# Two graph layers on one core: more tiles are left to the last stage, and VectorE adds the identity

### What is the reference?

```python
# x: (8192, 128), adj: (8192, 8192), all float32
neigh = adj @ x                                        # layer 0
l0    = x @ W_self.T + neigh @ W_neigh.T + b0
x1    = layernorm(x + l0)
A_t   = adj + eye(8192)                                # layer 1
d     = where(A_t.sum(1) > 0, A_t.sum(1) ** -0.5, 0)
hw    = x1 @ W1.T + b1
out   = layernorm(x1 + relu((d[:, None] * A_t * d[None, :]) @ hw))
```

### What was edited?

Rows 12 to 15 of layer 0 take no L tiles, and columns 8 to 15 of all rows become X tiles: 36 L and 100 X tiles in place of 87 and 49, still 392 in all. A row of the last stage has 1 to 8 tiles. The order of the rows in that stage is another. VectorE adds the identity on all sixteen diagonal tiles, and `add_own_g` is gone. All partial sums of the L tiles are in DRAM before row 12 begins, so they are read back with one signal instead of four.

```diff
+REST = NB // 2
+
 def late_tiles(row):
     s, r = divmod(row, SB)
-    end = NB - SB + 1 if row > NB - SB else SB * s
-    return [[("L", SB * u + r, j) for j in range(max(SB * u + r, SB * (s - 1)), end)] for u in range(s)]
+    if SB * s > REST:
+        return []
+    return [[("L", SB * u + r, j) for j in range(max(SB * u + r, SB * (s - 1)), SB * s)] for u in range(s)]
...
-    if not late:
+    if row < SB:
...
-ROW_AT = [0, 4, 8, 1, 5, 9, 15, 2, 6, 14, 10, 3, 13, 7, 11, 12]
+ROW_AT = [0, 4, 8, 15, 1, 5, 14, 9, 2, 13, 6, 11, 3, 10, 7, 12]
...
 def first_column(row):
-    return max(row, NB - SB + (row % SB > 0))
+    return max(row, REST)
 
 def last_steps():
     rows = [[("X", i, j) for j in range(first_column(i), NB)] for i in ROW_AT]
-    a, b, c, d = rows[:4]
-    head = a[:-1] + b[:-1] + c[:-2] + a[-1:] + c[-2:-1] + b[-1:] + d[:1] + c[-1:] + d[1:]
-    return head + [step for row in rows[4:] for step in row]
+    a, b = rows[:2]
+    return a[:-1] + b[:-1] + a[-1:] + b[-1:] + [step for row in rows[2:] for step in row]
...
-DIAGONAL = [t for t, (kind, i, j) in enumerate(STEPS) if kind == "L" and i == j]
+DIAGONAL = [t for t, (kind, i, j) in enumerate(STEPS) if kind in "LX" and i == j]
...
                 if k == 0:
-                    dve.wait_ge(s_lowback, 16 * (NB - NB // SB))
+                    dve.wait_ge(s_lowback, 16 * (NB - 1))
                 elif row == NB - 1:
                     dve.wait_ge(s_lowlast, 16)
-                elif row % SB == SB - 1:
-                    dve.wait_ge(s_lowfull[row // SB], 16)
...
-            def add_own_g(bank, row):
-                for c in range(KC):
-                    for part in (g_lo, g_hi):
-                        nc.tensor.matmul(bank[:, c * P:(c + 1) * P], part[:, row, c, :], ident_r[:, :],
-                                         start=False, stop=False)
...
                 high(bank, t, g_hi[:, col, :, :], g_lo[:, col, :, :], first).then_inc(s_hifree, 1)
-                if row == col:
-                    add_own_g(bank, row)
                 pe.wait_ge(s_lo, t + 1)
```

More of the change, by code:

```diff
@@ L156, in two_layers @@
         ident = sb("ident", [P, P])
-        ident_r = sb("ident_r", [P, P], fp32r)
         not_last = sb("not_last", [P, 1])
@@ L223, in two_layers @@
         s_lowback, s_lowlast = sem("low_back"), sem("last_low_back")
-        s_lowfull = [sem(f"full_low{u}_back") for u in range(NB // SB - 1)]
         s_acc, s_pj, s_relu = sem("row_sum_ready"), sem("row_projected"), sem("relu_ready")
@@ L420, in prepare_self @@
                 nc.vector.tensor_tensor(b0_col[:, :], b0_col[:, :], ident[:, LAST:P], ALU.add)
-                nc.vector.tensor_copy(ident_r[:, :], ident[:, :])
                 step_done(nc.vector.memset(ws_t[:, LAST:F], 0.0), 2)
@@ L677, in x1_back_in, with low_back_in @@
                                ).then_inc(s_x1back, 16)
-            def low_back_in(t, col, groups, signal):
+            def low_back_in(t, col, signal):
                 pool.wait_ge(s_lofree, t + 1)
-                pool.wait_ge(s_latest, 16 * groups)
+                pool.wait_ge(s_latest, 16 * len(GROUPS))
                 if col >= 1:
@@ L713, in _ @@
             held = [(t, col) for t, (kind, row, col) in enumerate(STEPS) if row == NB - 1 and kind in "FD"]
-            held_by = {col: t for t, col in held}
-            full = {SB * u + SB - 1: len(GROUPS) - NB // SB + 2 + u for u in range(NB // SB - 1)}
             for t in range(COUNT + 9):
@@ L733, in _ @@
                         x1_back_in(at, col)
[L734 to L738, removed]
+                        low_back_in(at, col, s_lowback)
                 if t == END0[NB - 1] + 4:
-                    low_back_in(END0[NB - 1], NB - 1, len(GROUPS), s_lowlast)
+                    low_back_in(END0[NB - 1], NB - 1, s_lowlast)
                 if t == COUNT + 3:
```

### What does the profiler show before the change?

The page is one execution under the profiler, slowest core; times in us unless marked ns, Lnnn a source line. Parts: engine busy times, 40 slices in busy tenths (PEclk is TensorE's granted clock), DMA queues, the critical chain, the costliest instruction groups (busy, mean ns, idle before and its releaser), DMA issues.

```text
span 1467.6 us, 16459 instructions
## 1 busy us (share of the span) xinstructions
PE 1458.0 (99%) x6552; PEld 1201.2 (82%) x6552; DVE 1020.5 (70%) x897; ACT 833.5 (57%) x601; POOL 280.7 (19%) x268
## 2 busy tenths in 40 slices
PE   9999999999999999999999999999999999999998
PEld 7888888888888888888888888888888888888887
DVE  6888778677675866657574575575565655759998
ACT  5666656556464645545453554554454444547897
POOL 0022102021120201002020020020020022133977
PEclk9999999999999999999999999999999999999999
DMA  9999999888887888878686787787887778989995
GB/s 360 385 373 366 334 345 333 311 324 305 302 307 282 302 303 259 324 265 319 231 298 248 241 321 269 254 312 265 268 286 270 259 270 331 395 276 395 352 368 197
DMA packets 71501, 447.79 MB, mean 305 GB/s; under 512 B 8656, under 2 KB 9808, under 8 KB 21376
## 3 DMA queue, kind: packets, MB, share of 16 engines
q1 hardware_dynamic: 60128, 415.72, 77.0%
q0 software_dynamic: 11024, 30.88, 6.9%
q10 hardware_dynamic: 272, 0.13, 0.0%
HBM read 427.82 MB, written 18.61 MB: 304 GB/s over the span
## 4 chain that ended last, share of the span: by engine, by line
PE 95%; DVE 2%; DMA 1%; issue 1%; ACT 0%; POOL 0%; POOLq 0%; SPq 0%; DVEq 0%
PE acc L770 34%; PE acc L776 17%; PE own L770 16%; PE late L770 11%; PE own L776 8%; PE late L776 5%; DMA raw<-tiles 1%; PE acc L790 1%; DVE a_lo L454 1%; DVE g_lo L454 1%; PE late L812 1%; PE ps_tr L798 0%; PE late L763 0%; PE acc L755 0%; DVE stats L470 0%
## 5 line engine op out<-in xcount | busy, mean ns | idle before, releaser
L454 DVE TENSOR_TENSOR a_lo<-raw,a_hi 128x2048 fp32r<-128x2048 f32 x359 | 820.9, 2289 | 420.4 <-ACT a_hi L286 419.0
L286 ACT ACTIVATE a_hi<-raw 128x2048 fp32r<-128x2048 f32 x359 | 688.1, 1918 | 554.4 <-PE own L770 321.6
L770 PE MATMUL acc<-a_hi,z_lo 128*128 128x512 f32 x1008 | 398.5, 395 | 0.3 <-ACT a_hi L286 0.2
L770 PE MATMUL acc<-a_hi,z_hi 128*128 128x512 f32 x1008 | 392.7, 390 | 0.0
L776 PE MATMUL acc<-a_lo,z_hi 128*128 128x512 f32 x1012 | 271.9, 390 | 0.4 <-DVE a_lo L454 0.2
L776 PEld LDWEIGHTS acc<-a_lo,z_hi 128*128 128x128 f32 x1012 | 189.1, 188 | 42.6 <-DVE a_lo L454 3.6
L770 PEld LDWEIGHTS acc<-a_hi,z_lo 128*128 128x128 f32 x1008 | 189.3, 188 | 41.2 <-issue 2.8
L770 PEld LDWEIGHTS acc<-a_hi,z_hi 128*128 128x128 f32 x1008 | 189.3, 188 | 40.3 <-issue 1.9
L770 PE MATMUL own<-a_hi,g_lo 128*128 128x512 f32 x492 | 191.6, 389 | 0.0
L770 PE MATMUL own<-a_hi,g_hi 128*128 128x512 f32 x492 | 191.4, 389 | 0.0
L770 PE MATMUL late<-a_hi,g_lo 128*128 128x512 f32 x332 | 132.2, 398 | 0.0
(11 more groups left out here) (186 smaller groups left out, 1053.1 us busy)
## 6 DMA issues: line engine op xcount, KB each, us to landing
raw<-tiles SPq DMA_DIRECT2D x391, 1024.0 KB, 6.1
low_spill<-raw POOLq DMA_DIRECT2D x24, 256.0 KB, 6.0
wide<-x_t POOLq DMA_DIRECT2D x16, 256.0 KB, 6.5
x_spill<-x POOLq DMA_DIRECT2D x16, 256.0 KB, 5.4
z_lo<-low_spill POOLq DMA_DIRECT2D x16, 256.0 KB, 8.8
low_spill<-low_own POOLq DMA_DIRECT2D x15, 256.0 KB, 5.3
z_hi<-x_spill POOLq DMA_DIRECT2D x15, 256.0 KB, 7.4
h<-x_t SPq DMA_DIRECT2D x4, 256.0 KB, 10.9
```

The lines of the kernel that those rows point to most:

```text
L286: nc.scalar.activation(a_hi_at[t], raw[:, n * TILE:(n + 1) * TILE].rearrange("p (c m) -> p c m", c=KC), ACT.Copy).then_inc(s_hi, 1)
L454: nc.vector.tensor_tensor(a_lo_at[t], raw[:, n * TILE:(n + 1) * TILE].rearrange("p (c m) -> p c m", c=KC), a_hi_at[t].bitcast(fp32), ALU.s ...
L770: done = nc.tensor.matmul(bank[:, :], part[:, c, :], a_hi_at[t][:, c, :], start=first and c == 0 and part is lo, stop=False)
```

### What were the times without the change?

| what | before |
|---|---|
| median of 3 runs | 1469.57 us (1468.9 to 1471.5) |
| the profiled execution: its own time, its span | 1469.38 us, 1467.6 us |
| TensorE busy | 1458.0 us (99%), 6552 products |
| VectorE busy | 1020.5 us (70%) |
| ScalarE busy | 833.5 us (57%) |
| moved by DMA | 447.79 MB, mean 305 GB/s |
| VectorE, `a_lo` from `raw` (L454), one | 2289 ns |
| ScalarE, `a_hi` from `raw` (L286), one | 1918 ns |
| VectorE, identity added in `raw` (L444), one | 684 ns, 12 times |
| load of a tile, issue to landing | 6.1 us |

### What was predicted before the run?

TensorE was taken to bound the kernel before and after, busy 1458 of 1467.6 us. 1469.6 - 3.4 (identity) = 1466.2 us, plus some tenths of stalls, gave 1466.5 us; range 1464.5 to 1472.0.

### Did it help?

| what | before | after |
|---|---|---|
| median of 4 runs each | 1469.74 us (1468.9 to 1471.5) | 1480.43 us (1479.23 to 1481.38) |
| the profiled execution: its own time, its span | 1469.38 us, 1467.6 us | 1479.23 us, 1477.4 us |
| TensorE products in the program's records | 6552 | 6520 |
| VectorE, ScalarE busy | 1020.5 us, 833.5 us | 1012.6 us, 830.0 us |
| moved by DMA | 447.79 MB | 444.61 MB |

A forecast was written before the change was run, and what follows sets the result against it.

The forecast's parts named there:

- The stage loses nothing to VectorE, ... spreading its row work over longer rows frees nothing on the path.: Last stage: TensorE's 2.72 us per tile, projections and identity account for nearly all time, though VectorE is busy 121.1 of 124.4 us.
- The sum: Last stage, rows of 6.25 tiles on average: VectorE needs 17.0 us a row, TensorE 17.9 us; tight but holds.
- The danger is in the transfers.: Last stage: tiles ask for 386 GB/s, with stores 381 GB/s, for some 286 us; just under the limit, some tenths of stalls.
- at worst a kernel of 1473 us: Rival: last stage draws at most 364 GB/s, its 109 MB take 300 us; chance of slower by over 0.2%: 0.21.
- What is removed from the path is the identity on TensorE ... 3.4 us in all.: Last stage, four rows: eight TensorE products, 0.84 us a row, go; VectorE takes over with four more additions of 0.68 us.

### Why was the prediction wrong?

The change was to leave 51 more tiles to the last stage and to take the identity from TensorE. The forecast was 1466.5 us, in a range of 1464.5 to 1472.0; the kernel took 1480.43 us in place of 1469.74.

**The main cause.** In the last stage ScalarE rounds tiles and finishes rows in one queue, and it reached the finish of a row before GpSimd had the row's scale and shift: it stood still for 41.1 us in place of 6.1, tiles came late, and TensorE paused for 15.4 us in place of 1.7. With rows finished and stored 11 tiles after their end in place of 8, and nothing else changed, these waits were gone and the kernel took 1468.76 us. With two of GpSimd's four operations left out (those that work out the shift) it took 1465.35 us.

**"The stage loses nothing to VectorE, ... spreading its row work over longer rows frees nothing on the path."** The fact was right; the step that failed is what it left out. The sum treated each engine as a rate, work per row against time per row (VectorE 17.0 us, TensorE 17.9 us), and as a rate that held: VectorE was busy for 88% of the stage. The schedule of a row's end, though, counts in tiles: VectorE makes the statistics after tile end+4, GpSimd works, and ScalarE finishes the row after tile end+8. The time that these four tiles give GpSimd is what changed. Before, with rows of at most 4 tiles, VectorE had row work between nearly all tiles and was busy for 97% of the stage; from the end of its split of tile end+4 to the end of ScalarE's rounding of tile end+8 I read 7.3 to 10.8 us in the trace, 8.9 us on average over 13 rows. After, with rows of up to 8 tiles, it was 4.9 to 8.2 us, 6.4 us on average over 14 rows. I read this so: work on an engine off the path had been pacing the others, and that pace hid GpSimd.

**GpSimd's time** wasn't in the sum at all. It wasn't counted that GpSimd makes a row's scale and shift by four operations, which ScalarE needs. From the start of the first to the end of the last they take 3.7 to 8.3 us before (6.4 on average) and 5.5 to 9.7 us after (7.7, both over 14 rows). One row in the changed kernel, the timeline of GpSimd:

```profile
1277.65 2.15 POOL L689 TENSOR_TENSOR pow_in<-mean_var,eps 128x4 f32<-128x4 f32 x1 [12.16 <-DVE mean_var L470]
1279.75 2.25 POOL L690 TENSOR_TENSOR shift<-mean_var,minus_one 128x4 f32<-128x4 f32 x1
1282.08 2.96 POOL L693 TENSOR_TENSOR rstd<-pow_in,minus_half 128x4 f32<-128x4 f32 x1
1285.11 1.89 POOL L696 TENSOR_TENSOR shift<-shift,rstd 128x4 f32<-128x4 f32 x1
```

of VectorE:

```profile
1277.48 2.26 DVE L451 TENSOR_TENSOR g_lo<-raw,g_hi 128x2048 fp32r<-128x2048 f32 x1
1279.65 4.49 DVE L451 TENSOR_TENSOR a_lo<-raw,a_hi 128x2048 fp32r<-128x2048 f32 x2
1284.06 0.68 DVE L441 TENSOR_TENSOR raw<-raw,ident 128x512 f32<-128x512 f32 x1
1284.67 2.28 DVE L451 TENSOR_TENSOR g_lo<-raw,g_hi 128x2048 fp32r<-128x2048 f32 x1
```

of ScalarE:

```profile
1280.11 1.92 ACT L284 ACTIVATE g_hi<-raw 128x2048 fp32r<-128x2048 f32 x1 [1.02 <-DMA raw<-tiles]
1287.04 1.65 ACT L361 ACTIVATE h<-h,shift,rstd 128x128 f32<-128x128 f32 x4 [5.01 <-POOL shift L696]
1288.60 1.90 ACT L284 ACTIVATE g_hi<-raw 128x2048 fp32r<-128x2048 f32 x1
```

and of TensorE:

```profile
1288.70 1.07 PE L765 MATMUL acc<-g_lo,g_hi 128*128 128x512 f32 x4
1290.64 0.47 PE L759 MATMUL acc<-g_hi,g_lo 128*128 128x512 f32 x1 [0.87 <-ACT g_hi L284]
```

The first GpSimd operation ends at 1279.80 us, 0.06 us after the subtraction of VectorE that began with it (1277.48 + 2.26), and the last at 1287.00, 0.05 us after another (1284.67 + 2.28). The third, a power, ends 0.9 us after the subtraction beside which it began. ScalarE has tile 332 rounded at 1282.0 us and stands until 1287.0 for the shift. Its next rounding ends at 1290.5, and 0.1 us later TensorE goes on.

At the end of the program the first, second and fourth operation take a tenth, and the power 1.04 us in place of 2.96. VectorE isn't idle there: it adds with one input in SBUF and one in PSUM, the memory that TensorE writes (`wide<-acc,z_lo`). GpSimd (start us, us, what; the chain of waits) and VectorE:

```profile
1468.26 0.19 POOL pow_in L689
...
1468.67 1.04 POOL rstd L693
...
1469.78 0.20 POOL shift L696
```

```profile
1468.24 0.49 DVE L548 TENSOR_TENSOR wide<-acc,z_lo 128x128 f32<-128x128 f32 x2
```

The Trainium skill, "GPSIMD Engine Reference", section "1. Specifications", says that GpSimd shares its SBUF interfaces with VectorE, with contention where a VectorE instruction is in a 2-port perf mode or has two SBUF inputs. These rows agree: the subtraction of 2.28 us reads `raw` and the rounded tile, both in SBUF, and 0.19 us become 2.15 us beside it. The trace of the kernel before also shows GpSimd's second operation beside two additions of VectorE that are equally long and large, the first with both inputs in SBUF, the other with one of them, `own`, in PSUM:

```profile
1407.34 0.68 DVE L529 TENSOR_TENSOR x<-x,z_hi 128x512 f32<-128x512 f32 x1
1407.44 0.65 POOL L695 TENSOR_TENSOR shift<-mean_var,minus_one 128x4 f32<-128x4 f32 x1
```

```profile
1384.77 0.68 DVE L521 TENSOR_TENSOR wide<-own,z_lo 128x512 f32<-128x512 f32 x1
1384.87 0.19 POOL L695 TENSOR_TENSOR shift<-mean_var,minus_one 128x4 f32<-128x4 f32 x1
```

Beside the first kind it took 0.65 us, both times that it began there, and ended with the addition; beside the second kind it took 0.19 to 0.20 us, four times. So it is VectorE's two inputs in SBUF that hold GpSimd up, and not that VectorE is busy.

**"The danger is in the transfers."** The fear was that the DMA engines can't bring a tile every 2.72 us for 286 us: likely some tenths of stalls, at worst a kernel of 1473 us. The loss was not there. With half of every last-stage tile left unloaded the kernel took 1481.03 us at 184 GB/s, no less than the 1480.43 us with all of it. Nor was 364 GB/s at a share of 0.97 a ceiling: the changed kernel drew 408 GB/s for 25 us. The share, the mean busy share of the 16 DMA engines, stood at 0.92 in the stage before and after.

**"What is removed from the path is the identity on TensorE ... 3.4 us in all."** The size was right, but the sum put VectorE's four more additions of 0.68 us at nothing. With the identity moved alone, in the kernel before, the time fell by 0.2 us where the interval is 1.3 us either way (ratio 1.000, 0.9991 to 1.0009): TensorE's pauses grew by 3.1 us, and its weight loads waited 4.7 us in place of 0.8 for the splits of VectorE, which was busy for 97% of that stage before anything was added. With two of GpSimd's four operations left out, the changed kernel was 4.1 us faster than the kernel before. So the 3.4 us can be had where neither ScalarE nor VectorE is late. The kernel before wasn't run with two operations; its pauses from 1200 us on are 1.7 us against 1.2, so I estimate that at most 0.5 of the 4.1 us come from that.

**Rows that end close together.** The new order of the last stage ends three pairs of rows 1 or 2 tiles apart, and GpSimd takes the two rows of a pair one after the other. With the same tiles ordered so that rows end at least 3 tiles apart the kernel took 1477.34 us, so this is 3.1 of the 10.7 us.

**Open.** With rows finished later, 4.7 us of pauses stay and the kernel is no faster than before. ScalarE then waits 11.9 us for VectorE's identity additions (1.3 us in the changed kernel), and these stand in VectorE's queue behind earlier tiles. That is read from the trace alone and wasn't tried. How much of the main loss is the shorter distance of four tiles and how much the longer GpSimd operations wasn't separated either: giving GpSimd three more tiles of time and giving it half the operations both took ScalarE's long waits away. As an estimate from the averages above, the shift came 3.8 us later against ScalarE's queue than before, 2.5 us of it from the shorter distance (8.9 to 6.4) and 1.3 us from the longer operations (6.4 to 7.7). That the lighter load of VectorE is what shortened the distance is my reading; no run gave VectorE its load back.

### What carries over to other kernels?

When stages are offset by a number of steps, list for each engine the small work of others that its queue will wait for, and compare the time that the offset gives with the time of that work. A change that takes load from an engine off the path can shorten the offset's time and uncover a wait that the sums of busy time don't hold. Price GpSimd's small operations as they are beside VectorE's instructions with two inputs in SBUF, and not as they are alone. To tell a queue that waits from a lack of bandwidth, halve the bytes: if the time stays, look at the waits of each engine in program order.

### What did the runs show of the hardware?

- A GpSimd addition on 128x4 elements took 2.15 us beside VectorE's subtraction of two tiles in SBUF (2.28 us), and ended within 0.1 us of the end of that. Four GpSimd operations in a row, one of them a power, took up to 9.7 us.
- It is VectorE's second input in SBUF that matters: beside VectorE's addition of 0.68 us with both inputs in SBUF a GpSimd multiplication on 128x4 elements took 0.65 us, beside one as long with an input in PSUM 0.19 us.
- A DMA share above 0.9 isn't a limit reached: at 0.94 the DMA engines gave 351 GB/s and at 1.00, 408 GB/s, and with half the bytes (share 0.55) the kernel was no faster.
- A record of TensorE at 99% busy held 15.4 us of pauses. Part of that is how it is drawn: a product is 0.39 us long and the next one starts after 0.227 us. The number of products of 512 columns in windows of 25 us (102 against 93) shows it.
